# All transfers of the first layer issued by SyncE in front, and every engine's turns, banks and fillers set anew

## The chip, the cores and the metric

The kernel runs on one Trainium2 chip, on 8 cores, each with its own share of the batch. The cores do not speak to each other. The metric is the device time in microseconds of the slowest core, so one late core sets it.

Names used below: PE is TensorE's matmul stream and PEld its weight loads; DVE is VectorE, ACT ScalarE, POOL GpSimd and SP SyncE. SPq and ACTq are the transfers that SP and ACT issue.

## The reference, cut to what matters

`x` is 64 x 64 x 128 (each core has 8 sequences of 64 rows), `ctx` is 64 x 64 x 256. Eight gated steps follow each other, and each adds to `x`:

```python
x = x + tanh(g_xattn[0]) * L0_xattn(ctx, layernorm(x), mask)      # masked cross attention, 8 heads
x = x + tanh(g_ffn[0])   * L0_ffn(layernorm(x), wqkv, wo, w1, w2) # two layers of rotary self attention + GEGLU
x = x + tanh(g_xattn[1]) * L1_xattn(layernorm(x), ctx, lens)      # patches: a scan over ctx rows, picked by lengths
x = x + tanh(g_ffn[1])   * L1_ffn(layernorm(x), Wg, A, B)         # low-rank experts, top 2 of 8
x = x + tanh(g_xattn[2]) * L2_xattn(ctx, layernorm(x), mask)      # cross attention on ctx itself
x = x + tanh(g_ffn[2])   * L2_ffn(layernorm(x), W1, W2)           # ternary weights, 8-bit rows, GELU
x = x + tanh(g_xattn[3]) * L3_xattn(layernorm(x), ctx, w_qkv)     # 16 heads, keys of ctx and of x
x = x + tanh(g_ffn[3])   * L3_ffn(layernorm(x), w1, conv, w2)     # ternary, a convolution over 3 rows, SiLU
```

What of it bears on the order of transfers: the first attention needs `w_src`, `ctx` transposed (`ctx_t`), `x` and `w_first`; the rotary layers need `w_qkv`, the rotary tables (`turning`), `w_o`, `w_1` and `w_2`; the patches need `ctx` by rows and the lengths (`lens`).

## The kernel before

**Tiles.** A core's 8 sequences of 64 rows make 4 tiles of 128 rows (numbers 0 to 3). Every tile goes through the same stages, and all data of a tile stays in SBUF.

**Stages and turns.** The work of each engine on a tile is a generator (`chain(i)`) that yields at the start of each named stage: `l0a_kv`, `l0a_yt`, `l0a_q` and so on for TensorE, up to `l3g_out`; `l0a_vs`, `l0a_dup`, `l0a_ht` and so on for ScalarE. A table of the kernel, `ORDER`, holds a string for every engine; each symbol is one turn: `0` to `3` lets the chain of that tile run its next stage, `A` to `D` that of a side chain (ScalarE's and GpSimd's work on the patches), and `.` the next stage of the engine's single work, which is not of a tile. So each engine has one fixed sequence, and an instruction that waits holds back all behind it on its engine. Stages signal each other with semaphores.

**Names of stages.** l0a is the first cross attention (`kv` keys and values, `yt` the turned normalised x, `q`, `sc` scores, `pt` turned probabilities, `pv` product with the values, `ot`, `out`); l0f0 and l0f1 are the two rotary layers, l1a the patches, l1f the experts, l2a, l2f and l2g the second attention and its ternary layer, l3a, l3f and l3g the last pair. In ScalarE's chain `l0a_dup` is a pair of small transfers that copy half of the values from one half of the partitions to the other; `l0f0_dup` is the same for a rotary layer and is SyncE's. `patch_sq` is ScalarE's first reading of `ctx` by rows, `rows0` to `rows3` its reading of the ternary weights.

**SyncE.** It first issues the transfers of the tuple `FIRST`, one behind the other. Then its turns begin: `chain(i)` with `l0f0_dup`, `l0f1_dup`, `second`, `third` and `store`, and the single work `load_rest`, which issues the groups of `REST`. Before, its sequence is

```
l0f0_dup.0 rest0 rest1 rest2 rest3 kept rest4 rest5 fetched l0f0_dup.1 rest6 rest7 rest8 rest9 l0f0_dup.2 ...
```

`kept` waits for the biases that VectorE splits and writes them to HBM; `fetched` waits for that write and reads them back as rows. ScalarE issues a few small groups (`BESIDE`) at the start, with `xin1`, the x of tiles 1 to 3.

**Banks.** PSUM has 8 banks. `BANK_TABLE` gives for each TensorE stage a bank per tile (a digit each), the number of banks and the stages that read it; `take(name)` waits until the bank's former readers are done.

**Fillers.** `WARM_TABLE` gives for a stage how many matmuls on the constant tile `still` (128 x 256, bf16, zeros) TensorE does for each tile once it has the bank and before it waits for the stage's data. Their results are overwritten. There are 256 of them.

Of the kernel before, what the change touches and what calls it, by code (L numbers as in the profile page):

```python
# [125 lines left out]

ORDER = {
    "pe": """
        .00110201312023021030321201123203123301122303311022.10310.20.3100231.2312032031230203130323130231221
        0130320231302130230320123120310212031203013010232312200331121231030212310320121331122003312012303320  # L130
        131202301231200210230123123012312031010112321301023112030
        """,
    "act": """
        ..000111203220133012231023031021110102303222331A203101BCD3220..13..32BCD03A0212301.3..03302001233232
        1.20311102303212301213031202031012302303212130132103202133112320032103201203133120132200313321102202
        00231320113120110231231120031321023100
        """,
    "dve": """
        313010200.1.1203001221312002230030310122..1112221233033030311102221333201.01223..1010...33002201.303
        2112212303303...12.330200133302223111200331223300112230330032011222310200303131031202233003200102030  # L140
        3230230131323122021023203231131022121131131210022111333133030323231122022020223030101012101313132110
        2322000332301312202010312103133132101210202120011112233202303232323232131320230111111111000000022223
        3332111110000213300
        """,
    "pool": """
        BADAB.D0.13012.2CC30123001112203233BDC0A12...3AD.CB..000333221121.30203120321031213200231132012310
        """,
    "sp": """
        0........1....23.02.13.201330211230
        """,  # L150
}
# [2 lines left out]
masks 2222 1 mask_rep
cum 3333 1 search
plugs 2222 1 plug
means 2222 1 centred
ternary_all 4444 1 steps  # L160
l0a_kv 4717 1 l0a_k
l0a_yt 2361 1 l0a_ht
l0a_q 4301 1 l0a_qs
l0a_sc 5444 2 l0a_sub
l0a_pt 2207 1 l0a_pts
l0a_pv 6622 2 l0a_o
l0a_ot 7456 1 l0a_ots
l0a_out 0632 1 l0a_x
l0f0_yt 1745 1 l0f0_hs
l0f0_qk 0602 2 l0f0_turned  # L170
l0f0_v 5240 1 l0f0_vs
l0f0_qkt 6520 2 l0f0_qts
l0f0_sc 0466 2 l0f0_sub
l0f0_pt 4206 1 l0f0_pts
l0f0_pv 4610 2 l0f0_o
l0f0_ot 5025 1 l0f0_ots
l0f0_wo 3336 1 l0f0_y1
l0f0_sh 5637 1 l0f0_y
l0f0_lt 4422 1 l0f0_lts
l0f0_hid 0406 2 l0f0_gated  # L180
l0f0_out 6121 1 l0f0_x
l0f1_yt 3443 1 l0f1_hs
l0f1_qk 4426 2 l0f1_turned
l0f1_v 2105 1 l0f1_vs
l0f1_qkt 6606 2 l0f1_qts
l0f1_sc 6632 2 l0f1_sub
l0f1_pt 6240 1 l0f1_pts
l0f1_pv 2520 2 l0f1_o
l0f1_ot 0301 1 l0f1_ots
l0f1_wo 4035 1 l0f1_y1  # L190
l0f1_sh 4325 1 l0f1_y
l0f1_lt 3640 1 l0f1_lts
l0f1_hid 6440 2 l0f1_gated
l0f1_out 3411 1 l0f1_x
l1a_yt 2435 1 l1a_ht
l1a_out 7672 1 l1a_x
l1f_yt 3430 1 l1f_ht
l1f_lg 1252 1 l1f_o
l1f_ot 0774 1 l1f_ots
l1f_out 3477 1 l1f_x  # L200
l2a_yt 7201 1 l2a_ht
l2a_sc 3155 2 l2a_sub
l2a_pt 7541 1 l2a_pts
l2a_pv 7141 1 l2a_o
l2f_qt 5765 1 l2f_qts
l2f_hid 5700 1 l2f_pre
l2g_qt 2431 1 l2g_qts
l2g_out 1035 1 l2g_x
l3a_yt 6274 1 l3a_ht
l3a_qkv 1444 2 l3a_part l3a_vs  # L210
l3a0_sc 0641 2 l3a0_sub
l3a1_sc 4466 2 l3a1_sub
l3a0_pt 2006 2 l3a0_pts
l3a0_pv 2513 1 l3a0_os
l3a1_pt 2240 2 l3a1_pts
l3a1_pv 7270 1 l3a1_os
l3a_tt 6124 1 l3a_o
l3a_ot 6301 1 l3a_ots
l3a_out 7045 1 l3a_x
l3f_qt 3161 1 l3f_qts  # L220
l3f_hid 5447 1 l3f_act
# [4 lines left out]
WARM_TABLE = """
l0a_kv 5 9 0 0
l0a_yt 9 0 0 0  # L230
l0a_q 0 0 2 0
l0a_ot 0 0 0 2
l0f0_yt 0 0 2 2
l0f0_qk 0 0 13 0
l0f0_v 0 0 3 6
l0f0_qkt 0 0 0 2
l0f0_sc 0 1 8 0
l0f0_pv 4 0 0 0
l0f0_sh 5 0 0 0
l0f0_lt 0 0 1 0  # L240
l0f1_v 0 4 7 4
l0f1_qkt 0 4 6 5
l0f1_sh 2 0 0 0
l0f1_lt 1 0 0 1
l1a_yt 0 0 0 2
l1f_lg 0 0 1 0
l1f_out 7 0 0 0
l2a_yt 0 0 16 0
l2f_qt 0 0 4 0
l2f_hid 0 0 18 8  # L250
l2g_qt 0 0 0 7
l2g_out 0 3 0 3
l3a_yt 0 8 6 0
l3a_qkv 0 0 4 0
l3a0_sc 0 0 0 15
l3a1_sc 0 0 6 0
l3a0_pt 0 0 5 0
l3a0_pv 0 3 0 0
l3a1_pt 0 0 0 1
l3a1_pv 0 2 0 0  # L260
l3a_ot 3 0 0 0
l3a_out 6 5 0 0
l3f_hid 0 0 2 0
l3g_qt 0 0 4 1
l3g_out 0 3 3 2
"""
# [304 lines left out]

# [1456 lines left out]
```

## Time and profile before

| | |
|---|---|
| median of 3 runs | 231.8 us (231.45 to 232.69) |
| profiled execution | 233.93 us |
| its span, slowest core (core 4) | 232.2 us |
| spans of cores 0 to 7 | 224.9, 225.2, 229.2, 223.4, 232.2, 222.9, 224.9, 226.3 us |
| granted TensorE clock, cores 0 to 7 | 1.000, 0.992, 0.970, 1.000, 0.976, 1.000, 0.991, 0.985 |
| busy on core 4: PE, DVE, ACT, POOL | 207.3, 172.0, 125.5, 88.1 us |

How to read it: the span is the time from the first to the last instruction of a core; the profiled execution's own time has 1.7 us around it. Clock is the share of full speed that TensorE was granted, as a mean over the span. "Issue" as the reason of an idle time means that the profile shows nothing that the engine waited for. The time from a transfer's issue to its landing is given for each transfer.

### The profile page before, as it was taken

How to read it: one execution, taken by the hardware profiler on the slowest of the kernel's cores; microseconds unless marked ns; L12 is line 12 of the kernel's file. 1: busy time of each engine (PE TensorE's matmuls, PEld its weight loads, DVE VectorE, ACT ScalarE, POOL GpSimd, SP SyncE). 2: the span in 40 equal slices, each digit the busy share in tenths (PEclk: the TensorE clock that was granted, in tenths of full speed). 3: DMA queues.
4: the chain of work that ended last, by engine and by line, in shares of the span. 5: the costliest groups of instructions: out<-in, count | busy, mean ns of one | idle time of the engine just before them, and what ended most of it. 6: DMA issues, size and time to landing. Idle time of an engine off the chain costs nothing.

```text
span 232.2 us, 5899 instructions; the slowest of 8 cores (222.9 to 232.2 us)
## 1 busy us (share of the span) xinstructions
PE 207.3 (89%) x2269; PEld 149.0 (64%) x2272; DVE 172.0 (74%) x508; ACT 125.5 (54%) x262; POOL 88.1 (38%) x161
## 2 busy tenths in 40 slices
PE   5799999874959999997999999997779899999994
PEld 2576765453848998644789988565655666675343
DVE  1377879984743774899777568989988989658763
ACT  2134535644427457586563614375795569764373
POOL 7577125894035487689901023401601000002000
PEclk9999999999597999999999999999999999999999
DMA  4911002985880000012300014300176000000001
GB/s 105 274 36 16 3 0 52 210 214 114 293 188 3 4 0 3 0 23 68 86 12 3 1 35 120 126 3 3 32 170 165 0 3 0 3 3 0 4 0 45
DMA packets 18599, 14.02 MB, mean 60 GB/s; under 512 B 12226, under 2 KB 16007, under 8 KB 18443
## 3 DMA queue, kind: packets, MB, share of 16 engines
q1 hardware_dynamic: 15695, 13.28, 21.8%
q10 hardware_dynamic: 2876, 0.37, 1.0%
q8 instruction: 18, 0.29, 0.5%
q14 instruction: 10, 0.08, 0.1%
HBM read 12.18 MB, written 0.28 MB: 54 GB/s over the span
## 4 chain that ended last, share of the span: by engine, by line
PE 70%; ACT 8%; issue 6%; DMA 5%; DVE 4%; SPq 2%; POOL 2%; POOLq 1%
PE ps_all L1499 9%; PE ps_all L1479 9%; DMA ctx_s<-in_ctx 5%; PE ps_all L1651 5%; PE ps_all L1849 5%; PE ps_all L1574 4%; PE ps_all L1800 4%; PE ps_all L1491 4%; PE ps_all L1624 4%; PE ps_all L1547 3%; PE ps_all L1604 2%; PE ps_all L1535 2%; ACT wide_b L928 2%; PE ps_all L1818 2%; PE ps_all L1588 2%
## 5 line engine op out<-in xcount | busy, mean ns | idle before, releaser
L619 POOL TENSOR_TENSOR rstd<-mv,minus_half 128x1 f32<-128x1 f32 x40 | 22.3, 560 | 60.7 <-DVE mv L1151 41.6
L1479 PE MATMUL ps_all<-still 128*128 128x256 bf16 x256 | 38.1, 281 | 3.2 <-ACT wide_a L866 1.8
L1479 PEld LDWEIGHTS ps_all<-still 128*128 128x128 bf16 x256 | 24.2, 101 | 16.7 <-issue 8.5
L1173 DVE TENSOR_REDUCE mx<-ps_all 128x8 f32<-128x512 f32 (+1 forms) x24 | 20.7, 868 | 13.4 <-PE ps_all L1604 7.2
L866 ACT COPY wide_a<-ps_all 128x512 f32<-128x512 f32 (+1 forms) x24 | 17.1, 726 | 20.4 <-PE ps_all L1499 17.5
L1499 PE MATMUL ps_all<-ident,wide_b 128*128 128x128 f32 x128 | 20.5, 293 | 4.3 <-issue 2.9
L619 POOL TENSOR_TENSOR wide_a<-wide_a,wide_b 128x512 f32<-128x512 f32 x16 | 22.3, 1414 | 4.8 <-DVE wide_b L1241 4.4
L1499 PEld LDWEIGHTS ps_all<-ident,wide_b 128*128 128x128 f32 x128 | 15.1, 150 | 8.6 <-issue 4.6
L866 ACT COPY wide_c<-ps_all 128x128 f32<-128x128 f32 (+2 forms) x24 | 11.6, 498 | 12.5 <-PE ps_all L1499 5.3
L882 ACT ACTIVATE wide_b<-wide_b 128x512 f32<-128x512 f32 (+1 forms) x20 | 14.3, 717 | 4.7 <-DVE wide_b L1176 4.7
L1176 DVE TENSOR_TENSOR wide_b<-ps_all,mx 128x512 f32<-128x512 f32 (+1 forms) x20 | 15.7, 796 | 0.5
L1574 PE MATMUL ps_all<-w_qkv,qt 128*128 128x512 f32 x32 | 15.2, 597 | 0.2 <-issue 0.2
L866 ACT COPY ht<-ps_all 128x128 f32<-128x128 f32 x20 | 5.1, 267 | 15.1 <-PE ps_all L1491 12.9
L1491 PE MATMUL ps_all<-ident,y 128*128 128x128 f32 x40 | 11.1, 297 | 1.6 <-DVE y L1157 1.6
L1651 PE MATMUL ps_all<-ht,w 128*128 128x128 f32 x96 | 12.5, 279 | 0.0
L895 ACT ACTIVATE wide_c<-ps_all 128x1024 f32<-128x1024 f32 x8 | 8.2, 1026 | 6.8 <-PE ps_all L1574 6.8
L1651 PEld LDWEIGHTS ps_all<-ht,w 128*128 128x128 f32 x96 | 11.4, 192 | 0.0
L1849 PE MATMUL ps_all<-w_conv,wide_c 128*64 128x512 f32 x48 | 11.2, 601 | 0.1
L737 POOL MEMSET wide_c<- 128x4 f32 x4 | 0.4, 101 | 27.6 <-DVE mv L1151 27.6
L1241 DVE TENSOR_TENSOR wide_b<-ps_all,turn 128x512 f32<-128x512 f32 x16 | 10.2, 681 | 0.0
L1227 DVE TENSOR_REDUCE den_and_least<-wide_c 128x16 f32<-128x1024 f32 x8 | 9.7, 1216 | 0.5 <-ACT wide_c L895 0.5
L1604 PE MATMUL ps_all<-wide_a 64*64 64x64 f32 x256 | 6.7, 246 | 3.6 <-issue 2.2
(254 smaller groups left out, 502.5 us busy)
## 6 DMA issues: line engine op xcount, KB each, us to landing
w_qkv<-in_w_qkv SPq DMA_DIRECT2D x2, 768.0 KB, 11.0
w<-in_w SPq DMA_DIRECT2D x3, 384.0 KB, 8.0
wide_c<-wide_c SPq DMA_DIRECT2D x16, 64.0 KB, 2.7
raw<-in_tern SPq DMA_DIRECT2D x1, 1024.0 KB, 8.2
wide_a<-in_k SPq DMA_DIRECT2D x4, 256.0 KB, 2.9
...
```

Source lines behind the costliest of these rows:

```text
L619: return gp.tensor_tensor(o, a, b, op)
L866: a.copy(to, of).then_inc(*done(name))
L882: a.activation(of[:, s, 0:width], of[:, s, 0:width], ACT.Exp, scale=scale).then_inc(*done(f"{n}_exp"))
L1173: v.tensor_reduce(most, of, AX.X, ALU.max).then_inc(*done(f"{n}_max"))
L1176: tt(to, of, bc(most, 3, of.shape[3]), ALU.subtract).then_inc(*done(f"{n}_sub"))
L1479: mm(ps_all[:, bank, 0:STILL], still[:, 0:P], still[:], start=True, stop=True)
L1491: nc.tensor.transpose(ps(name, 0, P), of, ident[:]).then_inc(*done(name))
L1499: m = nc.tensor.transpose(ps(name, c * P, P), of[:, c * P:c * P + P], ident[:])
L1574: m = mm(ps(f"{n}_qk", q * BANK, BANK), hs, w_qkv[:, L, q * INNER:q * INNER + INNER], start=True, stop=True)
L1604: m = mm(ps_all[64 * b:64 * b + 64, bank_of(f"{n}_sc", i) + h2, c * ROW:c * ROW + ROW], wide_a[r, s, col:col + 64], wide_a[r, s, BANK + co ...
L1651: m = mm(ps(f"{n}_hid", half * BANK + c * P, P), w_1[:, L, half, c, :], ht[:, s, :], start=False, stop=(c == FFC - 1))
L1849: m = mm(ps_all[64 * b:64 * b + 64, bank_of("l3f_hid", i), :], xt[:, s, b, tap:tap + ROW], w_conv[:, tap, :], start=False, stop=(tap == 2))
```

## The change

Seven transfers in five groups (`lens` has three, `ctx`, `w_o`, `w_10` and `w_2` one each) go from `REST` to the end of `FIRST`, so that SyncE issues them in front of its first turn. What remains of the rest has ten turns instead of fifteen, and `ORDER["sp"]` now puts six of them ahead of the first `l0f0_dup`:

```
rest0 kept rest1 fetched rest2 rest3 l0f0_dup.0 rest4 l0f0_dup.1 rest5 l0f0_dup.2 l0f0_dup.3 l0f1_dup.2 ...
```

where rest0 to rest7 are now `w_qkv1`, `w_11`, `w_ends`, `experts`, `tern`, `taps`, `b_t1`, `w_third`.

```diff
-        FIRST = ("w_src", "ctx_t0", "xin0", "w_first", "ctx_t1", "ctx_t2", "w_qkv0", "turning")
+        FIRST = ("w_src", "ctx_t0", "xin0", "w_first", "ctx_t1", "ctx_t2", "w_qkv0", "turning", "lens", "ctx", "w_o",
+                 "w_10", "w_2")
-        REST = ("w_o", "w_10", "w_2", "lens", "ctx", "w_qkv1", "w_11", "w_ends", "experts", "tern", "taps",
-                "b_t1", "w_third")
+        REST = ("w_qkv1", "w_11", "w_ends", "experts", "tern", "taps", "b_t1", "w_third")
...
-                for n, group in enumerate(REST[:4]):
+                for n, group in enumerate(REST[:1]):
...
-                for n, group in enumerate(REST[4:6], 4):
+                for n, group in enumerate(REST[1:2], 1):
...
-                for n, group in enumerate(REST[6:], 6):
+                for n, group in enumerate(REST[2:], 2):
```

The turns of all five engines are other ones, with the same stages. TensorE's start, by stages and tiles:

```
before: masks l0a_kv.0 l0a_yt.0 l0a_kv.1 l0a_yt.1 l0a_q.0 l0a_kv.2 l0a_sc.0 l0a_q.1 l0a_kv.3 l0a_sc.1 ...
after:  l0a_kv.0 masks l0a_kv.1 l0a_kv.2 l0a_yt.0 l0a_yt.1 l0a_q.1 l0a_kv.3 l0a_q.0 l0a_yt.3 l0a_yt.2 l0a_sc.0 ...
```

In l2 and l3 the order of the tiles is about 3, 2, 0, 1 before and 3, 1, 2, 0 after. ScalarE's `patch_sq` of the first tile stood behind `l0f0_qts.1` and now, for tile 3, stands behind `l0a_ots.2`; `rows0` stood behind `l0f0_ots.0` and now behind `l0f0_sq.1`, the last of the four squares. All four `l0a_dup` of ScalarE are issued before its first `l0a_exp`. Nearly every bank of `BANK_TABLE` has another number. Fillers, summed over the stages of a part and the four tiles:

| part | l0a | l0f0 | l0f1 | l1a, l1f | l2a | l2f, l2g | l3a | l3f, l3g | all |
|---|---|---|---|---|---|---|---|---|---|
| before | 27 | 47 | 34 | 10 | 16 | 43 | 64 | 15 | 256 |
| after | 36 | 34 | 26 | 6 | 26 | 25 | 9 | 13 | 175 |

In the first stages, tiles 0 to 3:

```diff
-l0a_kv 5 9 0 0
-l0a_yt 9 0 0 0
-l0a_q 0 0 2 0
-l0a_ot 0 0 0 2
+l0a_kv 5 0 0 0
+l0a_yt 0 0 2 0
+l0a_q 0 1 7 9
+l0a_sc 0 0 5 3
+l0a_pt 4 0 0 0
```

## Rows read from the trace of the kernel before

**Rows 1.** Spans and granted clocks of the cores

```profile
core 1: 225.2 us, clock 0.992
core 2: 229.2 us, clock 0.970
...
core 4: 232.2 us, clock 0.976
core 5: 222.9 us, clock 1.000
```

**Rows 2.** Page of core 4: TensorE's busy row, and the chain by engine

```profile
PE 207.3 (89%) x2269; PEld 149.0 (64%) x2272; DVE 172.0 (74%) x508; ACT 125.5 (54%) x262; POOL 88.1 (38%) x161
...
PE 70%; ACT 8%; issue 6%; DMA 5%; DVE 4%; SPq 2%; POOL 2%; POOLq 1%
```

**Rows 3.** Stretches of core 4: busy us (instructions) by engine, clock, DMA share, GB/s

```profile
12.00:36.00 24.00, 23.76 (x274) 16.40 (x273) 19.53 (x64) 11.25 (x26) 10.43 (x26) 1.00 0.06 10
54.00:60.00 6.00, 2.85 (x40) 2.35 (x39) 2.12 (x4) 2.15 (x6) 1.10 (x2) 0.77 0.61 148
60.00:66.00 6.00, 6.00 (x89) 5.17 (x89) 3.69 (x12) 3.70 (x10) 0.00 (x0) 0.66 0.99 255
66.00:72.00 6.00, 3.06 (x50) 2.58 (x49) 2.19 (x7) 1.88 (x5) 3.82 (x10) 0.91 0.38 112
```

**Rows 4.** Timeline of core 4, 35 to 70 us: start, length, engine, operation, idle before

```profile
35.97 0.73 SPq L583 DMA_DIRECT2D wide_c<-wide_c  x1
...
41.76 1.08 SPq L543 DMA_DIRECT2D ctx_s<-in_ctx  x1
...
45.42 1.02 ACT L895 ACTIVATE wide_c<-ps_all 128x1024 f32<-128x1024 f32 x1 [0.71 <-PE ps_all L1574]
...
53.59 0.42 ACT L842 ACTIVATE far<-ctx_s 128x256 bf16<-128x256 f32 x1 [3.75 <-DMA ctx_s<-in_ctx]
...
57.65 1.11 PE L1604 MATMUL ps_all<-wide_a 64*64 64x64 f32 x26 [2.17 <-issue]
...
69.71 0.81 PE L1499 MATMUL ps_all<-ident,wide_b 128*128 128x128 f32 x6 [2.94 <-issue]
```

**Rows 5.** Waits of core 5: ScalarE in 36 to 75 us, then TensorE

```profile
ACT far L842 <- DMA ctx_s<-in_ctx: 1.3, 1, 1.3
...
PE ps_all L1499 <- issue: 1.3, 1, 1.3
```

**Rows 6.** Timeline of core 4 at the start

```profile
2.44 2.04 PE L1870 MATMUL ps_all<-mask_all,ones 1*128 1x512 f32 x2 [2.44 <-DMA mask_all<-in_mask_f]
...
4.17 0.43 SPq L543 DMA_DIRECT2D turning<-in_turning  x1
...
14.03 0.61 PE L1673 MATMUL ps_all<-ctx_t,w_src 128*128 128x128 f32 x4
```

**Rows 7.** Core 2's first x (timeline), then 12 to 24 us of core 2 and of core 1

```profile
10.17 0.49 DVE L1292 BATCH_NORM_STATS2 stats<-xin 128x6 f32<-128x128 f32 x2 [8.29 <-DMA xin<-in_x]
...
12.00:24.00 12.00, 11.68 (x53) 9.09 (x53) 6.43 (x21) 3.05 (x6) 5.39 (x13) 0.50 0.07 12
...
12.00:24.00 12.00, 11.68 (x109) 8.80 (x109) 8.47 (x25) 4.63 (x10) 7.60 (x18) 0.86 0.09 15
```

**Rows 8.** Core 5: fillers by form, fillers in a stretch, all work in it

```profile
L1479 PE MATMUL ps_all<-still 128*128 128x256 bf16 x256 | 37.2, 276 | 3.2 <-ACT wide_a L866 1.8 <-DVE wide_b L1241 0.9 <-ACT wide_b L928 0.4
...
150.00:180.00 30.00, 10.70 (x82) 7.47 (x82) 0.00 (x0) 1.00 0.36 72
...
150.00:180.00 30.00, 25.70 (x226) 16.62 (x225) 27.27 (x83) 20.52 (x40) 5.68 (x11) 1.00 0.36 72
```

**Rows 9.** Core 4: one copy line of ScalarE's queue, and the ternary weights' transfer

```profile
L943 ACTq DMA_DIRECT2D wide_c<-wide_c x4: 634/636/921, 9.3 to 21.5; - x4
...
DMA to landing us min/median/max: 1.9/2.5/4.4
...
raw<-in_tern SPq DMA_DIRECT2D x1, 1024.0 KB, 8.2
```

More of the change, by code:

```diff
@@ L100 @@
     "load": """
-        rest0 rest1 rest2 rest3 kept rest4 rest5 fetched rest6 rest7 rest8 rest9 rest10 rest11 rest12
+        rest0 kept rest1 fetched rest2 rest3 rest4 rest5 rest6 rest7
         """.split(),
@@ L128 @@
     "pe": """
-        .00110201312023021030321201123203123301122303311022.10310.20.3100231.2312032031230203130323130231221
-        0130320231302130230320123120310212031203013010232312200331121231030212310320121331122003312012303320
-        131202301231200210230123123012312031010112321301023112030
+        0.12011303202213302103200132233110.003331222.11030232.0.13120321301231231012303120320313101212302210
+        3301313232131032103123012032012010323130230123130112230023011203131022012120032320011232031031232303
@@ L132 @@
+        120123102310101122013012310203123020322010123203013231020
         """,
     "act": """
-        ..000111203220133012231023031021110102303222331A203101BCD3220..13..32BCD03A0212301.3..03302001233232
-        1.20311102303212301213031202031012302303212130132103202133112320032103201203133120132200313321102202
-        00231320113120110231231120031321023100
+        .001.1201232330210321032D3100300A3233B0212321.120131...2C003123C21D13A201.3B320..1203131123332011122
+        203.003103213120123030201132302301312013201323010211203232030112321302011230233001231122033310011211
@@ L137 @@
+        02123000321202301201232103201320313020
         """,
     "dve": """
[L139 to L142, printed above, removed]
@@ L143 @@
-        3332111110000213300
+        103022110.230.3112002032213133.00.220013130.2220332131.13.01003330222311120.033122...11303022113.233
+        13011220012033...02113203311132221030302133102231133300221131003313222230001303311131323333302212131
+        3030201130112212101003311202012012020220033112202303230333310122130101311212122122320320203001020002
+        1113331322230011210030221023233030102011210120022001113311111212001313232232322320232303000010001222
+        1132333003200113020
         """,
@@ L145 @@
     "pool": """
-        BADAB.D0.13012.2CC30123001112203233BDC0A12...3AD.CB..000333221121.30203120321031213200231132012310
+        AACCB21003..2D1B.3D023100303322211DCA.1B..3120ADB..C.3331122201030.1230312130021203113220312001230
         """,
     "sp": """
-        0........1....23.02.13.201330211230
+        ......0.1.232130..132031203120
         """,
@@ L155 @@
 BANK_TABLE = """
[L156 to L223, printed above, removed]
+masks 3333 1 mask_rep
+cum 7777 1 search
+plugs 4444 1 plug
+means 3333 1 centred
+ternary_all 0000 1 steps
+l0a_kv 2621 1 l0a_k
+l0a_yt 7130 1 l0a_ht
+l0a_q 7725 1 l0a_qs
+l0a_sc 6630 2 l0a_sub
+l0a_pt 2450 1 l0a_pts
+l0a_pv 1361 2 l0a_o
+l0a_ot 3552 1 l0a_ots
+l0a_out 5204 1 l0a_x
+l0f0_yt 3533 1 l0f0_hs
+l0f0_qk 1506 2 l0f0_turned
+l0f0_v 0324 1 l0f0_vs
+l0f0_qkt 0622 2 l0f0_qts
+l0f0_sc 0216 2 l0f0_sub
@@ new lines @@
+l0f0_pt 5214 1 l0f0_pts
+l0f0_pv 4406 2 l0f0_o
+l0f0_ot 6407 1 l0f0_ots
+l0f0_wo 4053 1 l0f0_y1
+l0f0_sh 4702 1 l0f0_y
+l0f0_lt 6736 1 l0f0_lts
+l0f0_hid 5201 2 l0f0_gated
+l0f0_out 2315 1 l0f0_x
+l0f1_yt 7327 1 l0f1_hs
+l0f1_qk 6306 2 l0f1_turned
+l0f1_v 2255 1 l0f1_vs
+l0f1_qkt 0403 2 l0f1_qts
+l0f1_sc 0350 2 l0f1_sub
+l0f1_pt 1160 1 l0f1_pts
+l0f1_pv 2265 2 l0f1_o
+l0f1_ot 6762 1 l0f1_ots
+l0f1_wo 4354 1 l0f1_y1
+l0f1_sh 2034 1 l0f1_y
+l0f1_lt 7265 1 l0f1_lts
+l0f1_hid 5024 2 l0f1_gated
+l0f1_out 0621 1 l0f1_x
@@ new lines @@
+l1a_yt 1424 1 l1a_ht
+l1a_out 5743 1 l1a_x
+l1f_yt 6614 1 l1f_ht
+l1f_lg 7067 1 l1f_o
+l1f_ot 3541 1 l1f_ots
+l1f_out 3151 1 l1f_x
+l2a_yt 0357 1 l2a_ht
+l2a_sc 1162 2 l2a_sub
+l2a_pt 5061 1 l2a_pts
+l2a_pv 7275 1 l2a_o
+l2f_qt 0255 1 l2f_qts
+l2f_hid 4225 1 l2f_pre
+l2g_qt 6534 1 l2g_qts
+l2g_out 5754 1 l2g_x
+l3a_yt 4540 1 l3a_ht
+l3a_qkv 4631 2 l3a_part l3a_vs
+l3a0_sc 0522 2 l3a0_sub
+l3a1_sc 6040 2 l3a1_sub
+l3a0_pt 0620 2 l3a0_pts
+l3a0_pv 6537 1 l3a0_os
+l3a1_pt 6602 2 l3a1_pts
+l3a1_pv 3102 1 l3a1_os
@@ L224 @@
+l3a_tt 4554 1 l3a_o
+l3a_ot 1421 1 l3a_ots
+l3a_out 7503 1 l3a_x
+l3f_qt 2375 1 l3f_qts
+l3f_hid 1035 1 l3f_act
+l3g_qt 3376 1 l3g_qts
+l3g_out 5660 1 l3f_x
 """
 WARM_TABLE = """
-l0a_kv 5 9 0 0
-l0a_yt 9 0 0 0
-l0a_q 0 0 2 0
-l0a_ot 0 0 0 2
[L233 to L265, printed above, removed]
+l0a_kv 5 0 0 0
[3 more added lines that the diff above has]
+l0a_pt 4 0 0 0
+l0f0_yt 0 9 0 0
+l0f0_qk 0 5 0 8
+l0f0_sc 0 0 2 0
+l0f0_lt 0 0 10 0
+l0f1_qk 0 0 6 0
+l0f1_v 0 2 0 0
+l0f1_qkt 0 1 1 5
+l0f1_sc 0 1 0 4
@@ L266 @@
+l0f1_pt 0 1 1 0
+l0f1_pv 1 0 0 0
+l0f1_lt 0 0 0 3
+l1a_yt 0 0 1 0
+l1a_out 0 0 3 0
+l1f_lg 0 0 2 0
+l2a_yt 0 0 6 0
+l2a_pt 0 8 0 0
+l2a_pv 12 0 0 0
+l2f_qt 9 0 0 0
+l2f_hid 0 0 0 2
+l2g_qt 0 11 0 2
+l2g_out 0 1 0 0
+l3a0_pv 0 1 0 0
+l3a_ot 0 0 0 3
+l3a_out 0 0 5 0
+l3g_qt 0 8 0 0
+l3g_out 2 2 1 0
 """
```

## The prediction

> **What bounds the kernel now.** I read the cores first, then the page of the slowest, then stretches, and the single rows last. [Rows 1] say that the time is that of one core: 232.2 us on core 4, but 222.9 on core 5, with the same program. [Rows 2] say that TensorE is busy for 89% of core 4's span and holds 70% of the chain that ended last. Part of this is padding: 256 filler matmuls on the constant tile `still`. On core 5 they take 37.2 us, 10.70 of them in 150 to 180 us, where TensorE is busy for 25.70 of 30 us, so only 15.0 us there are the model's work [rows 8].
>
> Where does core 4 lose its 9.3 us against core 5? [Rows 3] show it: until 36 us TensorE is nearly full at full clock; in 54 to 60 it is busy for 2.85 of 6 us, in 66 to 72 for 3.06, and the granted clock is 0.77, 0.66 and 0.91. [Rows 4] give the events: SyncE issues ctx at 41.76, behind the first layer's weights; ScalarE, which works in a fixed order, sits 3.75 us on it until 53.59 (11.8 us after the issue); then TensorE stands twice in the middle of a group for "issue", 2.17 and 2.94 us, while the DMA engines are busy for 0.61, 0.99 and 0.38 of the three stretches [rows 3]. Core 5 waited 1.3 us for ctx and 1.3 us for issue [rows 5], and its clock stayed at full. So the late loads hurt by what they do on an unlucky core. A second kind of bad luck is at the start: core 2 gets x at 10.17 (it waited 8.29 us), and its clock is 0.50 in 12 to 24 us; core 1 has the same late x, a clock of 0.86 there, and ends 4.0 us earlier [rows 1, 7].
>
> **The change, part by part.**
>
> *Loads.* Seven transfers (lens 32 KB, behind 128, of_tile 256, ctx 512, w_o 512, w_10 384, w_2 384: 2.2 MB) are issued in front, behind turning, which was issued at 4.17 us. Seven issues of some 0.45 us (that row lasts 0.43 [rows 6]) put them at 4.6 to 7.8 us. The first burst ends near 12 us: in 12 to 36 the DMA share is 0.06 [rows 3]. At the 255 GB/s of the fullest stretch, 2.2 MB lengthen it by 8.7 us, and w_qkv1 (768 KB, now the first turn of the rest) by 3.0, to about 24 us. ctx, with 928 KB of these behind the old burst, lands at 12 + 3.6, some 16 to 18 us. Its first reader in ScalarE's new order stands behind the copies of tile 0's and tile 2's attention output, which need the whole attention ahead of them, so this wait goes. SyncE's own next waits are "kept" (on the biases) and "fetched"; both now stand ahead of l0f0_dup.0 instead of behind it. The bias write goes out behind the burst, so about 24 to 27 us, and the values that l0f0_dup.0 copies were ready at 35.97 [rows 4], so SyncE is free again in time.
>
> *What may be late next.* The ternary weights (1 MB) come right behind l0f0_dup.0, some 36 us; they took 8.2 us [rows 9], so 45 us. ScalarE reads them after the fourth square, which ran at 45.42 [rows 4]. That is even: I cost it at 0, with 0 to +1.5 as bounds (the upper is about the wait of core 5 for ctx).
>
> *Start of TensorE.* The order becomes kv.0, masks, kv.1, kv.2, yt.0, where it was masks, kv.0, yt.0, kv.1. Before, TensorE passed the wait for x with 5+9 fillers. One kv takes about 1.4 us at full clock (four matmuls in 0.61, four in 0.61, then the bias) [rows 6]. Two of them move into the wait: 2.8 us. The masks, 2.04 us in front where TensorE had nothing else to do [rows 6], now come behind kv.0, on a warm engine, where I count half, 1.0. The rest is 1.8 us; VectorE decides how much of it counts, as it has all four tiles to serve. Half: **-0.9**, bounds -1.8 and 0.
>
> *The slowest core's excess.* Without a burst at 37 to 70 us, the excess of core 4 has no source there. What is left is luck at the start. The lower bound is core 1's excess over core 5, 2.3 us, the upper core 2's, 6.3 [rows 1]. TensorE's stalls for "issue" will not vanish, as the burst only moves to 12 to 25 us; so I take the upper one: 6.3 for 9.3, **-3.0**, bounds -7.0 and 0 (the stalls keep their whole price).
>
> *Turns and fillers.* In l2 and l3 the fillers go from 138 to 73. A filler costs 0.13 us (10.70 us for 82 [rows 8]), so 65 are worth 8.5 us. But a filler stands mostly where TensorE would wait; taking it out shortens the run only where the new turns bring other work. They do to some degree: before, tiles 3, 2 and 0 went through these layers together and tile 1 alone behind; now 3, 1, 2, 0 follow each other evenly, so that matmuls of one fall beside VectorE's reductions of another. I take a fifth: **-1.7**, bounds 0 and -4.3 (half). In l0 the count goes from 108 to 96, no term. Bank numbers change who waits for whom to free a bank; every bank had several users before and has now, so 0, with +-1.0.
>
> *Sum.* The profiled execution took 233.93 us (span 232.2 and 1.7 around it), 2.1 above the median of 231.8. 233.9 - 0.9 - 3.0 - 1.7 = 228.3, less 2.1: **226.2 us**.
>
> **A rule against the change.** [Rows 9] show that the second of each pair of ScalarE's small copies between partitions (l0a_dup) lands in 2.5 us in the middle and 4.4 at most; only the first of the four, issued at 9.3 us, met the end of the burst. Now all eight copies are issued inside a burst. The Trainium skill, "DMA: Bandwidth & Descriptors", section "Queues, rings and completion order", says that each DMA engine goes round-robin between the queues it has work for, whole packets at a time. By that rule a copy on ScalarE's queue pays for a packet or two of SyncE's and not for its backlog, and the sum stays as it is; by a queue that is served only when the other is empty, the copies would land after 24 us. The trace can't tell the two apart, as only one pair of copies met a burst.
>
> **The rivals.**
>
> *Starved start (slower).* Eight copies at 4.4 us one behind the other, the first issued about 8.5 us, are 35 us; the burst's end at 24 to 25 us cuts this short, and the last land near 28. TensorE wants the third and fourth near 24 to 26, a little before the last stage of this layer begins. A stall of up to 4 us follows, and behind it the half clock, as on core 2: 4.0 us more than core 1 [rows 1]. 226.2 + 8 = **234**. It decides from the point where the copies take over 6 us each. The same mechanism could hold the bias load that VectorE waits for in order. Against it: the rows end at 4.4. Chance 0.15.
>
> *Gaps without fillers.* l3a alone goes from 64 fillers to 9. Where a gap of ScalarE or VectorE is then bare, TensorE idles and its clock may fall as on core 4 at 54 us. One such place costs 4.0: **230**; two, 234. For it: 4.3 us of 150 to 180 were idle even with the fillers. Against: core 5 held its full clock through these. Chance 0.10.
>
> *Hidden anyway.* The lists of waits of the six other cores name no wait for ctx, and the stalls for issue move along with the burst. Then the excess of 9.3 stays and the new turns bring nothing: between 230.9 (the start's 0.9 alone) and 231.8; **231**. Chance 0.15.
>
> *More than I count.* The excess falls to core 1's 2.3 (-7.0) and half of the filler time counts (-4.2): 233.9 - 0.9 - 7.0 - 4.2 - 2.1 = **220**. Chance 0.12.
>
> *The forecast*, 226.2, has 0.48, and its own range is 223.5 to 229.
>
> **How the numbers follow.** This kernel's runs can tell about 0.5% from no change, so faster is below 230.6 and slower above 233.0. Faster: 0.48 + 0.12, a third of "hidden anyway" and a part of the bare gaps, 0.68. Slower: 0.15 and half of the bare gaps, 0.20. The same: 0.12. The range from 221 to 234 us takes in the bounds of the excess and half of the starved start; it leaves out the far end of the last rival and of the first.
>
> **What would show it.** Right: no row of ScalarE waiting for ctx; a DMA share of about 0.9 until 22 to 26 us and low from 46 on; l0f0_yt.0 at or before 27 us; clocks at 1.00 in 40 to 80 us on all cores and a spread of the cores of 6 us or less; no new wait above 1 us on the ternary sums; TensorE's busy time down by about the fillers taken out (81, some 10 us) with an idle time that grows by less. Wrong: TensorE waiting in front of the l0a products of values with ScalarE's copies 6 us or more in flight; a clock of 0.50 in 12 to 36 us on several cores; a drop of the clock in 150 to 200 us; or an undisturbed core that still takes 223 us, which would put the whole gain on luck and none on the order.

## The result, and the profile after

The changed kernel took 238.47 us (median of 4 runs, 236.79 to 239.32), the kernel before 231.62 (230.99 to 232.69) on the same chip: a ratio of 1.030, 95% interval 1.022 to 1.038. It is slower by 3%, where 226.2 us were forecast, and outside of the range. In some executions, whatever the kernel, and in most of those of the last four experiments, all cores of a die have a clock of 0.81 for some 159 us; cores with a mean clock of 0.88 or less are left out of everything below.

The first view is again the cores, span and mean granted clock.

```profile
core 0: 237.2 us, clock 0.953
...
core 3: 228.7 us, clock 0.993
core 4: 232.4 us, clock 0.993
```

Against [rows 1] not only the slowest core is worse. The best one takes 228.7 us, where core 5 took 222.9. No core held its clock: in all its executions together, not one of 36 has a mean of 1.000, and the highest is 0.993. So there are two questions: where the best core loses 5.8 us, and what takes the clock away. I compare core 3 of after with core 5 of before (the line numbers of after are lower by 6 everywhere).

VectorE's last write of x in the first layer's attention (three timelines in this order: before core 5, after core 3, and a later experiment with the start mended, core 2; start and length, then the idle time and who ended it):

```profile
33.83 0.35 DVE L1197 SCALAR_TENSOR_TENSOR x<-ps_all,gate,xin 128x128 f32<-128x128 f32 x1 [0.35 <-PE ps_all L1711]
```

```profile
40.04 0.35 DVE L1191 SCALAR_TENSOR_TENSOR x<-ps_all,gate,xin 128x128 f32<-128x128 f32 x1 [0.24 <-PE ps_all L1705]
```

```profile
36.07 0.35 DVE L1191 SCALAR_TENSOR_TENSOR x<-ps_all,gate,xin 128x128 f32<-128x128 f32 x1 [0.24 <-PE ps_all L1705]
```

The change ends this attention at 40.4 us instead of 34.2. From there to the end of the span it is 188.3 us after, 188.7 before. The whole loss of the best core, and 0.4 more, is made in the first 40 us. The eight cores of each profile say the same: this write ends at 35.1 us in the median before (33.8 to 41.5) and at 42.8 after (40.4 to 46.3). The point is not one of equal work. By then the kernel before has also done `l0f0_yt` of three tiles and `l0f0_qk` of tile 0 (four matmuls in 1.88 us at 29.29), which the new order puts behind it. So by my estimate from these 1.88 us the start loses some 2 us more than the 6.2 say, and the rest gains as much more. This is TensorE at the start, core 3 of after:

```profile
4.03 1.22 PE L1667 MATMUL ps_all<-ctx_t,w_src 128*128 128x128 f32 x4 [1.72 <-DMA ctx_t<-in_ctx_t]
...
8.90 1.22 PE L1667 MATMUL ps_all<-ctx_t,w_src 128*128 128x128 f32 x4 [0.37 <-DMA ctx_t<-in_ctx_t]
...
13.81 1.22 PE L1667 MATMUL ps_all<-ctx_t,w_src 128*128 128x128 f32 x4 [2.12 <-DVE wide_c L1297]
14.83 1.06 PE L1669 MATMUL ps_all<-w_src,ctx_t 128*128 128x128 f32 x4
...
16.54 0.69 PE L1485 MATMUL ps_all<-ident,y 128*128 128x128 f32 x2
...
19.09 1.06 PE L1669 MATMUL ps_all<-w_src,ctx_t 128*128 128x128 f32 x4
...
22.80 1.13 PE L1529 MATMUL ps_all<-wide_a,qt 64*64 64x256 f32 x8
```

and the same of before, core 5:

```profile
10.46 0.30 PE L1491 MATMUL ps_all<-ident,y 128*128 128x128 f32 x1 [1.39 <-DVE y L1157]
10.60 1.15 PE L1479 MATMUL ps_all<-still 128*128 128x256 bf16 x9
11.58 0.61 PE L1673 MATMUL ps_all<-ctx_t,w_src 128*128 128x128 f32 x4
...
15.22 0.66 PE L1535 MATMUL ps_all<-wide_a,qt 64*64 64x256 f32 x8
```

Two things stand out. First, the third kv (13.81) waits 2.12 us for a VectorE operation at L1297. That is l0a_k of tile 0. It reads bank 2, and the change's table (`l0a_kv 2621`, before `4717`) gives bank 2 to the kv of tile 0 and of tile 2. VectorE's order has put this reader behind three y's and the masks, so it runs at 13.45 where before ran it at 10.23, and all eight cores have the wait, of 2.1 to 3.2 us:

```profile
11.60 0.35 DVE L1151 TENSOR_SCALAR y<-xin,mv,rstd 128x128 f32<-128x128 f32 x1 [0.17 <-POOL rstd L613]
...
13.45 0.31 DVE L1297 SCALAR_TENSOR_TENSOR wide_c<-ps_all,narrow,mask_row 128x128 f32<-128x128 f32 x1
```

Behind the waiting kv.2 in TensorE's fixed order stand yt.0 and yt.1, whose y was ready at 11.95; they run at 16.54. Second, four kv matmuls take 1.06 us until 20 us. Before, they take 0.61 from 11.58 on, right behind nine fillers. 1.06 against 0.61 points to the lower clock level (1.2 for 2.4 GHz); the profile has no clock record of core 3 ahead of 25.1 us, so the 1.00 that it prints there says nothing, and the durations have to tell it. The first scores come at 22.8 us instead of 15.2. On all eight cores of after their first matmuls take 1.13 us (they start at 22.6 to 25.8 us); before, seven cores had 0.66 (14.8 to 18.6 us) and only core 2 had 1.13.

The loads themselves did what they were to do. The stretches of core 3 (busy us of PE, PEld, DVE, ACT and POOL, clock, DMA share, GB/s):

```profile
12.00:24.00 12.00, 10.04 (x42) 7.19 (x43) 4.57 (x17) 2.20 (x8) 6.73 (x22) 1.00 0.95 287
24.00:36.00 12.00, 12.00 (x201) 8.82 (x201) 9.10 (x29) 6.14 (x11) 2.47 (x5) 1.00 0.16 40
```

The burst ends near 24 us, and no core waits for ctx any more [rows 4, 5]. But VectorE has 4.57 us of work in 12 to 24, half of the 9.17 that core 5 of before had there.

The clock goes twice. Every core of after falls to half clock near 190 us for 3.4 to 10.2 us, and cores 0, 1 and 2 also at 36 to 40 us, for 10 to 14 us. Ahead of 190 us two waits stand in the timeline of core 3:

```profile
178.97 1.09 PE L1493 MATMUL ps_all<-ident,wide_b 128*128 128x128 f32 x8 [1.23 <-DVE wide_a L1170]
...
187.83 1.09 PE L1794 MATMUL ps_all<-wide_a,qt 32*64 32x512 f32 x8 [1.72 <-DVE wide_a L1170]
```

All eight cores have both, with the same lengths within 0.01 us. They too are waits for a bank: l3a0_pt of tile 3 and l3a0_sc of tile 0 take banks 0 and 1, which l3a1_sc (of tile 3, then of tile 1) holds until VectorE has read it (L1170). And after has 22 fillers in l3, where before had 79.

### The profile page after: what moved, and what is told of

It reads as the page before. It is cut to its first block, busy times and chain, and to the rows that moved or that the text cites. A ratio compares the mean times of both kernels' runs of the same rounds, so it can differ in the third digit from the quotient of the medians.

```text
span 237.2 us, 5745 instructions; the slowest of 8 cores (228.7 to 237.2 us)
## 1 busy us (share of the span) xinstructions
PE 209.6 (88%) x2188; PEld 146.8 (62%) x2191; DVE 171.8 (72%) x508; ACT 125.3 (53%) x262; POOL 88.2 (37%) x161
## 3 DMA queue, kind: packets, MB, share of 16 engines
q10 hardware_dynamic: 2876, 0.37, 1.0%
## 4 chain that ended last, share of the span: by engine, by line
PE 57%; DVE 25%; issue 7%; ACT 4%; DMA 3%; POOL 3%; DVEq 1%; ACTq 1%; POOLq 0%; another core or an unknown queue 0%
PE ps_all L1493 8%; PE ps_all L1568 5%; PE ps_all L1473 5%; PE ps_all L1843 5%; PE ps_all L1645 4%; DVE mx L1167 4%; PE ps_all L1794 3%; PE ps_all L1618 3%; DMA xin<-in_x 3%; PE ps_all L1485 3%; DVE den_and_least L1221 2%; PE ps_all L1541 2%; DVE wide_b L1235 2%; PE ps_all L1529 2%; PE ps_all L1812 2%
## 5 line engine op out<-in xcount | busy, mean ns | idle before, releaser
L1473 PE MATMUL ps_all<-still 128*128 128x256 bf16 x175 | 27.0, 280 | 2.8 <-POOL still L616 1.1
L1473 PEld LDWEIGHTS ps_all<-still 128*128 128x128 bf16 x175 | 16.7, 101 | 11.5 <-issue 6.2
L1493 PE MATMUL ps_all<-ident,wide_b 128*128 128x128 f32 x128 | 19.4, 287 | 3.6 <-ACT wide_b L876 1.9
L860 ACT COPY wide_a<-ps_all 128x512 f32<-128x512 f32 (+1 forms) x24 | 17.1, 726 | 10.2 <-PE ps_all L1493 6.3
L1493 PEld LDWEIGHTS ps_all<-ident,wide_b 128*128 128x128 f32 x128 | 14.8, 147 | 7.0 <-issue 2.5
L1568 PE MATMUL ps_all<-w_qkv,qt 128*128 128x512 f32 x32 | 17.1, 662 | 0.9 <-ACT qt L884 0.8
L1170 DVE TENSOR_TENSOR wide_b<-ps_all,mx 128x512 f32<-128x512 f32 (+1 forms) x20 | 15.9, 794 | 0.5
L1485 PE MATMUL ps_all<-ident,y 128*128 128x128 f32 x40 | 11.9, 325 | 1.0 <-DVE y L1151 0.9
L1794 PE MATMUL ps_all<-wide_a,qt 32*64 32x512 f32 x64 | 10.5, 729 | 2.4 <-DVE wide_a L1170 1.7
L1843 PE MATMUL ps_all<-w_conv,wide_c 128*64 128x512 f32 x48 | 11.2, 600 | 0.3
L1485 PEld LDWEIGHTS ps_all<-ident,y 128*128 128x128 f32 x40 | 5.8, 156 | 8.2 <-DVE y L1151 2.9
```

The costliest lines, as they stand in the source:

```text
L860: a.copy(to, of).then_inc(*done(name))
L1170: tt(to, of, bc(most, 3, of.shape[3]), ALU.subtract).then_inc(*done(f"{n}_sub"))
L1473: mm(ps_all[:, bank, 0:STILL], still[:, 0:P], still[:], start=True, stop=True)
L1485: nc.tensor.transpose(ps(name, 0, P), of, ident[:]).then_inc(*done(name))
L1493: m = nc.tensor.transpose(ps(name, c * P, P), of[:, c * P:c * P + P], ident[:])
L1568: m = mm(ps(f"{n}_qk", q * BANK, BANK), hs, w_qkv[:, L, q * INNER:q * INNER + INNER], start=True, stop=True)
```

## The experiments

Each is the changed kernel with one edit, or the kernel before with one part of the change. "Full" is the number of cores over all its executions with a mean clock of 1.000 (0.998 and up), of those not left out, with the median span of these full cores. This separates the level of an undisturbed core from the luck of the slowest. In the first group's runs of before, 42 of 150 cores were full, at 223.0 us, and the slowest of eight was mostly near 232. The changed kernel itself ran only beside the 231.6 us of the result, so an experiment's time is read against that of the kernel before beside it, and against the change by the spans of the cores.

### The loads alone

The kernel before with the loads of after, and only those moved in SyncE's order.

```
-        FIRST = (..., "w_qkv0", "turning")
+        FIRST = (..., "w_qkv0", "turning", "lens", "ctx", "w_o", "w_10", "w_2")
```

> The transfers moved to the front on the old turns, banks and fillers (SyncE's turns alone adapted to ten loads). Theory A (the new turns and banks at the start cost the time, the loads do not): 228 to 232 us against 231.6, ctx no longer waited for, the start as before with the last first-attention update on VectorE near 36 us on an undisturbed core. Rival B (the longer burst costs it): 236 us or more, with TensorE waiting for ScalarE's copies, as these take 8 us here too.

Measured: 233.73 us (10 runs) beside 233.88 of before, ratio 0.995, 0.987 to 1.002. Full: 23 of 80 at 224.2 us. So the loads are not the loss. They are no gain either: the undisturbed core pays 1.2 us, and the slowest gets it back. What it pays with is seen on five cores of the profile, core 0 the worst:

```profile
20.11 0.27 PE L1491 MATMUL ps_all<-ident,y 128*128 128x128 f32 x1
24.93 1.05 PE L1547 MATMUL ps_all<-wide_c 64*64 64x17 f32 x32 [4.54 <-DMA wide_c<-wide_c]
...
24.00:36.00 12.00, 11.02 (x138) 7.50 (x139) 5.73 (x19) 2.88 (x8) 0.61 (x2) 0.59 0.16 37
```

This is the "starved start" of the prediction: the products of values wait 4.5 us for ScalarE's copies, of which the second of each pair took 5.3 to 15.0 us to land (median 9.7), and the clock is 0.59 behind it. Core 0 took 230.6 us. Cores 4 and 6 waited 2.5 us each at the same place, and their clock fell too; cores 1 and 7 waited 1.1 us, kept it there, and took 224.2 and 223.9. In the full change TensorE waits for these copies on no core, since everything else at the start is later still.

### Another bank for the third kv

```
-l0a_kv 2621 1 l0a_k
+l0a_kv 2641 1 l0a_k
```

> The changed kernel with one digit of the bank table changed: the keys and values of tile 2 go to bank 4 instead of bank 2, which tile 0's use. Theory A1 (the wait of TensorE for VectorE's reading of bank 2 holds the whole start, 2.1 to 3.2 us): the last update of the first attention 2 to 3 us earlier, 236 us or less against 238.5. Rival (TensorE would wait there for something else, or VectorE is the limit): 238 to 239 us.

Measured: 235.93 us (6 runs), beside 233.88 of before: by the medians 1.009 of it, where the change has 1.030. kv.2 starts at 11.2 us without a wait (core 1), the first scores at 20.21, and the last l0a_x is written at 37.6 instead of 40.4 (cores 1 and 3; 39.3 on core 0). The rate stays low: four matmuls still take 1.06 us at 16.5. The typical core (clock 0.99, the fall near 190 us in it) takes 226.9, where after has 229.5.

### Another order at the start

yt.0 and yt.1 ahead of kv.2; banks as in the change.

```
-        0.12011303202213302103...
+        0.10121303202213302103...
```

> The changed kernel with TensorE's two transposes of the normalised x (tiles 0 and 1) put ahead of the third product of keys and values, and nothing else. Theory A2 (the transposes behind that product are late, 16.5 us against 10.5 before, and all scores behind them): first scores 3 to 5 us earlier and 234 to 236 us. Rival B (the burst): no change, 238 us.

Measured: 240.62 us (4 runs). The last l0a_x is at 39.1, 1.3 us earlier, as kv.2 still waits 1.00 us for bank 2 and everything runs at the low rate. The same typical core takes 229.8, no better than after's 229.5. The order alone is worth nothing that can be measured, and the 234 to 236 us of the theory were missed.

### Fillers at the first waits

```
-l0a_kv 5 0 0 0
-l0a_yt 0 0 2 0
+l0a_kv 5 9 0 0
+l0a_yt 9 0 2 0
```

> The changed kernel with 18 fillers more at the two first waits of TensorE: 9 ahead of kv.1 and 9 ahead of yt.0, where the kernel before had them; order and banks stay. Theory 'cold engine': the half rate until about 24 us comes from the bare wait for x, so with fillers four kv matmuls take 0.61 us and not 1.06 from about 14 us on, the last l0a_x comes at 38 to 39 us instead of 40.4, and the time is about 236.5 against 238.5. Rival 'bank and turns alone set the start': kv.2 still waits 2 to 3 us for bank 2, the fillers only run ahead of that wait, and the last l0a_x stays at 40 or later, with a time of 238 or more.

Measured: 237.37 us (10 runs, 230.86 to 239.36), before 233.17 in the same batch. The ratio is given as 0.999, 0.992 to 1.006, but that of the medians is 1.018; the executions scatter too far for a verdict between 0 and 2%. The step itself is clear on core 0:

```profile
8.34 2.10 PE L1473 MATMUL ps_all<-still 128*128 128x256 bf16 x9
10.23 1.06 PE L1667 MATMUL ps_all<-ctx_t,w_src 128*128 128x128 f32 x4
...
14.18 0.71 PE L1667 MATMUL ps_all<-ctx_t,w_src 128*128 128x128 f32 x4 [1.32 <-DVE wide_c L1297]
14.73 0.61 PE L1669 MATMUL ps_all<-w_src,ctx_t 128*128 128x128 f32 x4
```

With the fillers the full rate is there from 14.7 us instead of some 24, though kv.2 still waits for its bank. The last l0a_x comes at 37.2 on core 0 and at 39.0 on core 2, whose clock fell once at 16 us; 14 full cores of 80 take 227.6 us. "Cold engine" holds for its part, 1.4 to 3.2 us at the last l0a_x of these two cores. The other six lie at 39.4 to 43.1, and the median of the eight is 40.5 against 42.8 in the change, so the fillers alone bring some 2 us and not on every core.

### The three together

The last three edits in one kernel:

```
+        0.10121303202213302103...
+l0a_kv 2641 1 l0a_k
+l0a_kv 5 9 0 0
+l0a_yt 9 0 2 0
```

> The changed kernel with both of these and with the nine fillers of before at the second product of keys and values and at the first transpose. Theory A3 (TensorE also runs at half rate until 24 us since it has no fillers in its waits at the start: 1.06 us for four matmuls that took 0.61): four matmuls in 0.61 us from 12 us on, the start as quick as before, 231 to 234 us. Rival B: 237 us or more, as the copies on ScalarE's queue still take 8 us.

Measured: 233.77 us (12 runs), before 233.88; ratio 0.994, 0.984 to 1.004. Full: 38 of 92 at 223.1 us, level with before's 223.0. TensorE on core 2:

```profile
13.95 0.38 PE L1485 MATMUL ps_all<-ident,y 128*128 128x128 f32 x2
14.16 0.61 PE L1667 MATMUL ps_all<-ctx_t,w_src 128*128 128x128 f32 x4
...
19.53 0.66 PE L1529 MATMUL ps_all<-wide_a,qt 64*64 64x256 f32 x8
```

The last l0a_x is at 36.4, 4.0 us earlier than in the change (in the median of the eight cores 36.8 against 42.8). Alone the bank brings 2.8, the fillers 1.4 to 3.2, the turns 1.3; they overlap. The 2.2 us that are left against before are about what the loads alone cost (36.7 us with them on their best cores; 38.3 in the median of the eight, as five of them waited for the copies). So three small edits at the start take back the loss of a core at full clock, and the rest of the new order is good for this much: from the last l0a_x to the end of the span it needs 186.3 us where before needed 188.7, with the work of l0f0 in it that before does ahead of this point.

But 54 of its 92 cores were not full, and the slowest core still decided the time.

### Fillers in the last layer

The kernel of "the three together", with these lines more:

```
+l3a_qkv 0 0 7 0
+l3a0_sc 0 0 0 5
+l3a0_pt 0 8 0 0
```

The fillers stand one stage ahead of the waits of 1.24 and 1.72 us and not at them: a stage's fillers come behind its wait for the bank, so they can't cover that wait.

> The kernel with the start mended (turns, bank 4 for kv of tile 2, fillers at the first waits) and 20 fillers more in the last layer's attention: 7 ahead of l3a_qkv.2, 8 ahead of l3a0_pt.1, 5 ahead of l3a0_sc.3. Theory 'gaps without fillers': the half clock at 186 to 191 us that 5 of 8 cores showed comes from the two bare waits of 1.24 and 1.72 us at 175 and 184 us; with fillers nearly no core shows it, the undisturbed core takes 223 to 224, and the time falls by about 2 us, to 231.5 or so. Rival: the fillers delay the copies behind them by as much as the clock gives, cores at full clock take 224.5 or more, and the time stays at 233.8.

Measured: 232.28 us (8 runs), before 233.17; ratio 0.992, 0.987 to 0.998, a small gain. Full: 45 of 62 at 223.6 us, 0.5 above the 223.1 without them (0.9, as before itself had 222.6 in this batch and not 223.0). No core of the profile shows a fall near 190 us any more, where four of eight did without these fillers. The same stretch on core 0, first without the new fillers, then with them:

```profile
168.00:184.00 16.00, 12.04 (x121) 6.60 (x121) 15.42 (x30) 11.20 (x25) 1.80 (x4) 1.00 0.14 35
184.00:200.00 16.00, 15.48 (x222) 9.93 (x223) 9.30 (x10) 9.40 (x12) 0.00 (x0) 0.68 0.01 2
```

```profile
168.00:184.00 16.00, 14.02 (x139) 8.22 (x139) 14.82 (x32) 10.78 (x24) 2.07 (x4) 1.00 0.28 63
184.00:200.00 16.00, 14.93 (x280) 10.96 (x281) 11.38 (x14) 13.04 (x21) 0.00 (x0) 1.00 0.01 2
```

TensorE is busy for 2 us more ahead of 184, and the clock stays at 1.00 behind it instead of 0.68.

### And fillers ahead of the attention's outputs

Four of the eight cores of the last profile still fell at 32.6 to 33.6 us, and so had three of the kernel without l3 fillers. In four of these seven cases TensorE was full ahead of it, in a stretch of one-row and 17-column matmuls; in the other three (core 1 of the one, cores 2 and 5 of the other) it had stood for "issue" for 1.96, 1.26 and 0.71 us. This adds to the last kernel:

```
+l0a_out 4 4 4 4
```

> As the kernel with 20 fillers more in the last layer, and 4 more ahead of each of the four l0a_out, near 28 to 33 us, where 3 of 8 cores fell to half clock for 10 to 14 us. Theory: the fall there follows a stretch of one-row and 17-column matmuls and can be filled; cores at full clock become 3 in 4 instead of 4 in 10, and the time is about 230. Rival: the fall follows a stall for issue that fillers do not reach; the share of cores that fall stays, the 16 fillers cost up to 1.8 us on every core, and the time is 233 to 235.

Measured: 229.18 us (4 runs, 228.11 to 235.3), before 233.17; ratio 0.985, 0.979 to 0.992. It beats both kernels, the kernel before by 1.5%, and on four executions. The cores of its profile:

```profile
core 0: 224.8 us, clock 1.000
...
core 3: 225.1 us, clock 1.000
...
core 7: 228.4 us, clock 0.985
```

Full: 29 of 32 at 225.1 us. That is a curious winner: each of its cores at full clock is 2.5 us slower than before's 222.6, and it wins because nearly all of them are at full clock.

### The control: the kernel before with few fillers in l3

The last layer's 79 fillers of before replaced by the 22 of after, nothing else:

```
-l3a_yt 0 8 6 0
-l3a_qkv 0 0 4 0
-l3a0_sc 0 0 0 15
...
+l3a0_pv 0 1 0 0
+l3a_ot 0 0 0 3
...
```

> The kernel before, with the last layer's fillers of the changed one (22 instead of 79) and nothing else. Theory 'gaps without fillers': bare gaps near 175 to 190 us let the clock fall on most cores, which costs 1 to 3 us there and shows as a half clock between 180 and 200 us; the time is 233 to 235 against 231.6 to 233.9. Rival 'fillers are padding that costs': the run gets shorter by a part of 57 fillers (7.4 us), at a fifth 1.5 us, with no fall of the clock.

Measured: 237.11 us (6 runs), before 233.17; ratio 1.0225, 1.017 to 1.028. Full: 7 of 48. This is more than the 233 to 235 us that the theory expected. Those seven cores take 223.2 us, so at full clock fewer fillers changed nothing that shows (before: 41 of 136 at 222.6). Four of the eight cores of its profile fall at 169 to 176 us, near a bare wait such as core 0's. In 150 to 170 us TensorE is busy there for 14.61 of 20 us, where core 5 of before had 16.75:

```profile
169.86 1.41 PE L1792 MATMUL ps_all<-wide_a,qt 32*64 32x512 f32 x8 [1.55 <-DVE wide_a L1395]
...
150.00:170.00 20.00, 14.61 (x164) 10.70 (x166) 18.76 (x78) 14.67 (x29) 6.22 (x12) 1.00 0.33 73
170.00:178.00 8.00, 8.00 (x41) 4.55 (x38) 5.95 (x11) 5.00 (x9) 0.00 (x0) 0.57 0.40 85
```

```profile
150.00:170.00 20.00, 16.75 (x148) 11.44 (x150) 18.25 (x69) 14.46 (x29) 5.13 (x10) 1.00 0.53 106
```

All eight cores have the wait of 1.54 or 1.55 us, and cores 6 and 7 a second one of 1.86 and 1.85 behind it, and yet these two kept a clock of 1.000, with 15.06 and 15.23 us busy; cores 3 and 5 fell with 16.52 and 16.40. So neither the wait nor the busy time of these 20 us says which core falls. What is shown is the sum: 57 fillers, which I had priced as time to be saved, cost some 2% when they are taken away (six executions, all of one batch).

### The last four

The medians of these four (242.97 to 248.48, before 244.85) can't be compared. Only the counts and spans of the cores are used; before had 22 full of 72, at 223.2 us.

The changed kernel, and these lines alone:

```
+l0a_out 4 4 4 4
+l3a_qkv 0 0 7 0
+l3a0_sc 0 0 0 5
+l3a0_pt 0 8 0 0
```

> The changed kernel with its start as it is, and only the 36 gap fillers (20 in the last layer's attention, 4 ahead of each l0a_out). It divides the loss. Theory: both parts count and add up. The start keeps its 6 us, so cores at full clock take some 230 (229.5 with the fall near 190, less 1.5, plus 1.8 of fillers), but the excess of the slowest core shrinks from 9 to 4, and the time is 233 to 235.5. Rival 'the start is all': the excess stays, 238 or more. Rival 'the gaps are all': 231 or less.

The start is as in the change. Full: 34 of 44 at 229.8 us; the one execution of which no core is left out took 234.4. Both parts of the theory are seen: a core at full clock stays 6.6 us behind (229.8 against 223.2, some 2 us of it the price of the 36 fillers by the two experiments above), and the clock now holds, on 34 of 44 cores where it had been none of 36. One execution is too little for the time.

The best kernel with half of them ahead of the outputs:

```
-l0a_out 4 4 4 4
+l0a_out 2 2 2 2
```

> The kernel with the mended start and both groups of gap fillers, with 2 instead of 4 ahead of each l0a_out. Theory: the 16 fillers cost 1.5 us on each core (225.1 against 223.6 at full clock); with 8, cores at full clock take 224.4. If the clock still holds on 9 of 10 cores the time is 228.4; if the fall at 32 us comes back on a part of them, 230 to 232.

Full: 19 of 24 at 224.5 us. The level of 224.4 that was expected is there, so half of the l0a_out fillers cost about half; whether the clock holds as often (29 of 32 with all) can't be told from this.

The best kernel with a smaller burst:

```
-        FIRST = (..., "lens", "ctx", "w_o", "w_10", "w_2")
+        FIRST = (..., "lens", "ctx")
+        REST = ("w_qkv1", "w_11", "w_ends", "experts", "w_o", "w_10", "w_2", "tern", ...)
-        ......0.1.232130..132031203120
+        ......0....1.232130..132031203120
```

> The kernel with the mended start and both groups of gap fillers, with w_o, w_10 and w_2 (1.28 MB) behind the first l0f0_dup again and the rest in front. Theory 'the burst still costs a little at the start': x lands no earlier, but ScalarE's copies land in 6 us instead of 8 to 9, and cores at full clock take 224.5 instead of 225.1, with the time at 228.5 to 229.5. Rival: a burst beside 37 to 50 us brings back the stalls for issue of the kernel before, and the time is 231 or more.

Full: 12 of 20 at 224.4 us, seven more at 0.99 and 227.4; the one execution of which no core is left out took 229.5. As expected for the level. No verdict on the time.

And the best kernel, unchanged:

> The kernel with the mended start and both groups of gap fillers once more, as 4 runs of it are few. Theory: 229.2 us, a ratio of 0.985 to the kernel before, with 9 of 10 cores at full clock and 225 us. Rival 'lucky runs': the share of cores at full clock falls to that of the kernel without the fillers ahead of l0a_out (7 of 10), and the time is 232.

Full: 24 of 32 at 225.4 us; the one execution of which no core is left out took 230.2. The level repeats, and 3 in 4 cores held their clock, less than the 29 of 32 before and nearer to the rival's 7 of 10. But the cores that did not are others. Without the l0a_out fillers, all 17 of 62 that were not full had a mean clock of 0.978 or less; with them it is one of 32, and in this repeat again one of 32, the other seven having 0.985 or 0.992. So the long fall is all but gone both times, and what is left are short ones. The 1.5% of gain rests on four runs and one batch, with this as weak support.

## Why the prediction was wrong

**Loads: right as a mechanism, without the gain.** ctx came in time (17.9 us), the burst ended at 24, the ternary weights (5.0 us to land) held nobody, the biases came at 25.8. The seven issues took until 11.9 us and not 7.8, as several lasted over 1 us (2.13 the longest). The loads alone are worth nothing in the time, and the sum had no term for what they cost at the start: 2.5 us at the last l0a_x of the best cores.

**Start of TensorE, -0.9: the step that failed.** It measured +6.2 us at the last l0a_x, of which the three edits take back 4.0 and the loads explain most of the rest. None of the rivals had this loss, and the slowest of them ended at 234, well short of 238.5. I counted what moved into the wait for x at the price of a warm engine, and called the masks cheaper "on a warm engine", while the same diff took out the 9 + 9 fillers that had stood there. The masks took 1.91 us behind kv.0, hardly less than their 2.04 in front. I had summed the fillers of l0 (108 to 96, "no term") and not looked at which were gone. The second half of the failure is the sentence on banks, "0, with +-1.0", because "every bank had several users before and has now". How many users a bank has says nothing. What counts is where the previous user's reader stands in its engine's order, and what is queued behind the writer: kv.0 and kv.2 in one bank, its reader at 13.45 us behind three y's and four mask casts, and yt.0 behind kv.2. That is 2.8 us from one digit.

**Slowest core's excess, -3.0: missed.** Median of the slowest core less the typical undisturbed one was 9.1 us before (232.1 less 223.0). With the loads alone it is 7.8 (232.0 less 224.2), so by these medians the burst at 37 to 70 us was a source of it, and removing it is worth 1.3 us. This is about what the burst at the start costs. In the change the excess is 7.3 (236.8 less 229.5), against 6.9 in the four executions of before beside it (231.6, less the 1.7 around the span, less 223.0). It did not shrink, as the falls near 190 and 36 to 40 us are new sources. The predicted clocks of 1.00 in 40 to 80 hold only on cores 3 to 7.

**Turns and fillers, -1.7: a size near it at full clock, by luck, and the sign wrong in the time.** From the last l0a_x to the end the new order needs 2.4 us less at full clock (the kernel with the three edits, 186.3 against 188.7). But the -1.7 was a fifth of the fillers' time, and taking 57 fillers out of the kernel before saved nothing at full clock, so what saves is the order of the turns. In the change itself only 0.4 of it is left, as each core falls near 190 us. The rival "gaps without fillers", at 0.10, was the truth of this step: it wanted a drop in 150 to 200 us, and all 8 cores have one. Against it I had held that core 5 kept its full clock through the same gaps; but core 5 had before's fillers in them. The control shows 2% for them alone.

**Starved start, 0.15.** It gave 234 and "slower", but its place is not where the change loses: in after TensorE does not wait for the copies. With the loads alone it does, on five of eight cores (4.5, 2.5, 2.5, 1.1 and 1.1 us), with copies in flight for 4 to 15 us. In after they land in 2.4 to 12.4 us (core 3). Neither of my two readings of the queue holds: "a packet or two" is too little, and "after the burst" too late, as the first two of core 3, issued at 7.3 and 8.0, landed 7.1 us later in the middle, long before the burst's end. ScalarE's queue moved 0.37 MB in 2,876 packets on this core, 129 bytes each, so by my estimate a copy of 16 KB is 127 packets, 8 on each of 16 engines. In 8.5 to 12 us, with copies waiting, the two queues (SyncE's first; packets, MB, share of the 16 engines) did this:

```profile
q1 hardware_dynamic: 404, 0.92, 89.5%
q10 hardware_dynamic: 201, 0.02, 4.0%
```

A packet of SyncE's took 0.12 us there (89.5% of 16 engines' 3.5 us, by 404). Eight of them ahead of a copy's eight would be 1.0 us, and the copy would land 3.5 us after its issue, not 7.1. The Trainium skill, "DMA: Bandwidth & Descriptors", section "Queues, rings and completion order", says that each engine goes round-robin between the queues it has work for, by whole packets. With the profile's packets as the unit this does not give the 7.1 us, so where the copies spend their time stays open.

**Signs that came true.** Of the wrong signs on my list, the drop of the clock in 150 to 200 us is there in the change, and so is the low rate behind 12 us, on all eight cores, though by the durations and not by the clock record; TensorE waiting for copies is not. l0f0_yt.0, due at 27, ran at 39.8; the new order puts it behind all four l0a_out, where before it stood ahead of three of them, so 27 was never to be had. TensorE's busy time went up on the slowest core, not down by 10 us (209.6 against 207.3), and on the best one it stayed (202.8 against 202.6), though 81 fillers are gone; work at half clock lasts longer and takes their place.

Added up: the undisturbed core lost 5.8 us (228.7 against 222.9), and a typical one 6.5 (229.5 less 223.0). The start explains 4.8 of this, which the three edits give back (229.5 to 224.7 at equal clock), and the fall near 190 us 1.6 (224.7 to 223.1); the 224.7 is the median of seven cores only. With the excess of the slowest unchanged, 231.6 and 6.5 are 238.1, measured 238.5.

What stays open: why the clock falls at 32 to 40 us, and on some cores only. In the profiles of the change, the bank alone, the order alone, the first waits' fillers, the three together and the l3 fillers, 13 of 48 cores fall there. On eight of them TensorE had stood for "issue" for 0.7 to 2.0 us just ahead, and no core had such a stall in this layer and kept its clock; the other five fell with none. Four fillers ahead of each l0a_out removed nearly all of these falls, and no core of that profile has the stall. That they work is shown, and not by which of the two ways.
